# Four-layer GNN on one core: exponentials also in PSUM, softmax chain cut into pieces, message update pipelined

**Trace summary.** One profiled execution on the slowest core, in us unless ns is written; L12 is line 12 of the kernel. 1 busy time (PEld: TensorE's weight loads), 2 busy tenths in 40 slices (PEclk: granted clock), 3 DMA queues, 4 the chain that ended last, 5 costly groups with the idle time before them and its releaser, 6 DMA issues. The chain is left out here.

```text
span 3433.6 us, 57353 instructions
## 1 busy us (share of the span) xinstructions
PE 2542.9 (74%) x11170; PEld 1807.8 (53%) x11171; DVE 2358.7 (69%) x6774; ACT 1238.3 (36%) x2727; POOL 2190.6 (64%) x2233
## 2 busy tenths in 40 slices
PE   4779999964676665688888898888889636666661
PEld 3456666642454443466666676666666424444440
DVE  8766666644666666666666546777774448888888
ACT  2122222212333333566666453333333423333331
POOL 0067777737777774677777407777771367777774
PEclk8789999986877777799999999999999867777776
DMA  3145555544444443688888613333332044444441
GB/s 90 45 142 173 174 171 169 172 100 114 126 125 126 125 125 47 212 263 261 264 261 263 141 47 102 103 102 102 101 102 24 29 120 129 127 127 128 128 89 37
DMA packets 235559, 453.84 MB, mean 132 GB/s; under 512 B 49949, under 2 KB 149685, under 8 KB 235446
## 3 DMA queue, kind: packets, MB, share of 16 engines
q0 software_dynamic: 99840, 274.68, 30.6%
q1 hardware_dynamic: 135606, 178.02, 15.4%
HBM read 380.24 MB, written 72.28 MB: 132 GB/s over the span
## 5 line engine op out<-in xcount | busy, mean ns | idle before, releaser
L1664 DVE TENSOR_TENSOR acc<-acc,psum 128x256 f32 (+2 forms) x2080 | 877.5, 422 | 417.2 <-PE psum L1148 259.8
L1148 PE MATMUL psum<-G,onehot 128*128 128x256 f32 x2496 | 770.0, 404 | 147.4 <-DVE acc L1664 126.1
L1148 PEld LDWEIGHTS psum<-G,onehot 128*128 128x128 f32 x2496 | 426.0, 190 | 377.0 <-DVE acc L1664 277.5
L687 POOL DMA_INDIRECT G<-table_gcn,srcI x416 | 394.9, 949 | 304.5 <-DVEq L1620 175.0
L687 POOL DMA_INDIRECT G<-table_msg,srcI x416 | 394.8, 949 | 173.7 <-issue 87.4
L687 POOL DMA_INDIRECT G<-table_gate,srcI x416 | 407.0, 978 | 146.9 <-issue 89.2
L1302 PE MATMUL psum<-G,onehot 128*128 128x258 f32 (+1 forms) x576 | 229.5, 553 | 3.9 <-DVE G L1856 1.0
L1180 PE MATMUL psum<-w_gate,HT 128*128 128x256 f32 x832 | 218.8, 386 | 0.0
L687 POOL DMA_INDIRECT G<-table_heads,srcI x144 | 151.1, 1049 | 92.5 <-DMA table_heads<-H 48.9
L866 ACT ACTIVATE HT<-HT 128x512 f32<-128x512 f32 x104 | 65.5, 630 | 367.3 <-DVE HT L1673 367.3
L1996 DVE SCALAR_TENSOR_TENSOR G<-H,G 128x256 f32<-128x256 f32 x416 | 175.7, 423 | 31.7 <-issue 15.0
(11 more groups left out here) (313 smaller groups left out, 4989.4 us busy)
## 6 DMA issues: line engine op xcount, KB each, us to landing
H<-gate_rows SPq DMA_DIRECT2D x416, 128.0 KB
gate_rows<-HT SPq DMA_DIRECT2D x52, 512.0 KB
HT<-dloc_rows SPq DMA_DIRECT2D x52, 512.0 KB, 4.4
gate_rows<-Q SPq DMA_DIRECT2D x46, 512.0 KB
HT<-in_edge_attr SPq DMA_DIRECT2D x52, 128.0 KB
G<-table_gcn,srcI POOLq DMA_INDIRECT x416
G<-table_gate,srcI POOLq DMA_INDIRECT x416
G<-table_msg,srcI POOLq DMA_INDIRECT x416
```

The source lines that it names most:

```text
L687: pool.indirect_dma_start(out=places[b][:, k, 0:width], out_offset=None, in_=table, in_offset=bass.IndirectOffsetOnAxis(ap=srcI[:, step:st ...
L1148: nc.tensor.matmul(banks[4 + k % 2][:, 0:D], onehot[:, k, :], G[:, k, 0:D], start=True, stop=True).then_inc(ph("mm"), 1)
L1664: nc.vector.tensor_tensor(acc[:, bass.ds(reg, 1), 0:width], acc[:, bass.ds(reg, 1), 0:width], banks[sums_in[k % len(sums_in)]][:, 0:width] ...
```

**Starting point.**

- median of 3 runs: 3428.46 us (3425.68 to 3429.05)
- profiled execution: 3435.48 us, span 3433.6 us
- PE busy: 2542.9 us (74%)
- VectorE (DVE) busy: 2358.7 us (69%)
- ScalarE (ACT) busy: 1238.3 us (36%)
- GpSimd (POOL) busy: 2190.6 us (64%)
- granted TensorE clock, mean: 0.873 of full speed

**Task.**

```python
# layer 0, second half, and layer 3: softmax attention over the edges of a target
def attention(h, heads):                    # 1 head in layer 0, 8 heads of 32 in layer 3
    e = leaky_relu(a_src[src] + a_dst[dst], 0.2)
    m = segment_max(e, dst, n)
    e = exp(e - m[dst])
    alpha = e / (segment_sum(e, dst, n)[dst] + 1e-16)
    return segment_sum(h[src] * alpha[:, :, None], dst, n)

# layer 2: message passing with an update
messages = relu(concat([x[row], x[col]]) @ W_msg + b_msg)
aggregated = segment_sum(messages, col, n)
h = relu(concat([x, aggregated]) @ W_upd + b_upd)
out = layernorm(h) * gamma + beta
# every layer: h = relu(layernorm(x)); x = x + layer(h)
```

**Change tried.**

- Last attention pass (8 heads): the exponentials are written a second time, to PSUM bank 2, and the product that scales the gathered rows reads them there. Sums then use three PSUM banks in place of four.
- Both attention passes: the softmax chain of the next round is cut into some fifteen pieces, one between two adds, with waits moved ahead of the next piece. For the last round the chain is run by itself after the sums of the round before. The transposed one-hot of 8 heads moves from VectorE to ScalarE (Abs, then Relu). With 1 head VectorE builds the one-hot matrices singly with a tensor-scalar operation in place of four at a time with a tensor-tensor operation.
- Message pass: ScalarE makes the transposed one-hot from broadcast target numbers (Abs, Relu) and the TensorE transposes go. The update's product with a tile's own rows, and its bias, is done once per round inside the pass, and kept in `HT`.
- After the message pass: update, layer norm, residual add, next norm and the heads' product run as one software pipeline over the tiles, with norms in five parts.

```diff
-SUM_BANKS = (0, 1, 2, 3)
+SUM_BANKS = {1: (0, 1, 2, 3), HEADS: (0, 1, 3)}
...
+        weights_ps = PS[:, 2, 0:P]
...
-            with loop(1, TURNS) as it:
+                group(0, b, b == 0, 3)
+            with loop(1, TURNS - 1) as it:
                 for b in range(RING):
-                    group(it, b, False)
+                    group(it, b, False, 3)
+            for b in range(RING):
+                group(TURNS - 1, b, False, min(3, LEFT + RING - 1 - b))
             for b in range(LEFT):
-                group(TURNS, b, False)
+                group(TURNS, b, False, LEFT - 1 - b)
 
...
+                def target_onehots(g, reused):
+
+                    act.wait_ge(*ph.at("dloc_in", 16 * (g + 1)))
+                    if reused:
+                        act.wait_ge(*ph.at("ad_mm", 2 * g))
+                    nc.scalar.activation(onehot_T, dloc_T, ACT.Abs, bias=iota_col[:, 0:1], scale=-1.0).then_inc(ph("far"), 1)
+                    act.wait_ge(*ph.at("far", g + 1))
+                    nc.scalar.activation(onehot_T, onehot_T, ACT.Relu, bias=ones[:, 0:1], scale=-1.0).then_inc(ph("turned"), 1)
+
+                def exps(g, b, reused):
 
                     act.wait_ge(*ph.at("small", g + 1))
+                    if heads > 1:
+                        if reused:
+                            act.wait_ge(*ph.at("scaled", 4 * g))
+                        nc.scalar.activation(weights_ps, z_all[:, 0:n], ACT.Exp).then_inc(ph("ex"), 1)
...
-                    after = 2 if it is not TURNS else LEFT - 1 - b
                     if heads > 1 and after > 0:
+                        target_onehots(g + 1, True)
                         block_onehots(ROUND * g + ROUND, (2 * b + 2) % RING, not first_group)
                         block_onehots(ROUND * g + ROUND + GROUP, (2 * b + 3) % RING, True)
+                    if heads > 1 and after == 1:
+                        scores_of(g + 1, it + (b + 1) // RING, (b + 1) % RING, True)
                     if after > 0:
-                        exps(g + 1, (b + 1) % RING)
+                        exps(g + 1, (b + 1) % RING, True)
                         if heads == 1:
                             scales(g + 1, (b + 1) % RING)
-                    if heads > 1 and after > 1:
+                    if heads > 1 and after > 2:
                         scores_of(g + 2, it + (b + 2) // RING, (b + 2) % RING, not first_group)
...
-            def msg_evac(j, q):
-                act.wait_ge(*g3.at("oh_tr", 4 * j + 4))
-                nc.scalar.activation(onehotT_msg[:, (4 * q) % ROUND:(4 * q) % ROUND + 4, :],
-                                     banks[2].rearrange("p (k n) -> p k n", k=4), ACT.Copy).then_inc(g3("oh_evac"), 1)
+            def msg_onehotT(it, b, j, q, reused):
+
+                if q == 0:
+                    act.wait_ge(*g3.at("dloc_in", 16 * it + 16))
+                if reused:
+                    act.wait_ge(*g3.at("qmm", 4 * j - ROUND + 4))
+                place = onehotT_msg[:, 4 * q:4 * q + 4, :]
+                nc.scalar.activation(place, dlocT_msg[b][:, 4 * q * P:(4 * q + 4) * P].rearrange("p (k n) -> p k n", k=4),
+                                     ACT.Abs, bias=iota_col[:, 0:1], scale=-1.0).then_inc(g3("away"), 1)
+                act.wait_ge(*g3.at("away", j + 1))
+                nc.scalar.activation(place, place, ACT.Relu, bias=ones[:, 0:1], scale=-1.0).then_inc(g3("oh_evac"), 1)
+            def own_rows_in(it, reused):
+
+                if reused:
+                    act.wait_ge(*g3.at("own_mm", 2 * it))
+                nc.scalar.activation(HTs[:, 0, :, :].rearrange("p b c -> p (b c)"),
+                                     HT[:, bass.ds(it, 1), :, :].rearrange("p a b c -> p (a b c)"),
...
+            for s in range(NT + HEADS_AT + 1):
...
+                c = s - HEADS_AT
+                if 1 <= c < NT + 1:
+                    act.wait_ge(*n4b.at("tr", 2 * c))
+                    if c >= 3:
+                        act.wait_ge(*n4b.at("mm", 2 * c - 4))
+                    nc.scalar.activation(G[:, (c - 1) % 2, 0:D], banks[4 + (c - 1) % 2][:, 0:D], ACT.Copy).then_inc(n4b("ht"), 1)
+                if 0 <= c < NT:
+                    act.wait_ge(*n4b.at("rstd", [hi > c for lo, hi in FIVES].index(True) + 1))
+                    nc.scalar.activation(H[:, c, 0:D], X[:, c, :], ACT.Relu, bias=nmr[:, c:c + 1],
+                                         scale=rstd[:, c:c + 1]).then_inc(n4b("h"), 1)
+                b = s - NORM_AT
+                if 0 <= b < NT:
+                    act.wait_ge(*n4.at("rstd", [hi > b for lo, hi in FIVES].index(True) + 1))
+                    nc.scalar.activation(H[:, b, 0:D], H[:, b, 0:D], ACT.Identity, bias=nmr[:, b:b + 1],
+                                         scale=rstd[:, b:b + 1]).then_inc(n4("normed"), 1)
+                if s < NT:
+                    act.wait_ge(*n4.at("tr", 2 * s + 2))
+                    if s >= 2:
+                        act.wait_ge(*n4.at("mm", 2 * s - 2))
+                    nc.scalar.activation(HTs[:, s % 2, :, :].rearrange("p b c -> p (b c)"), banks[s % 2][:, 0:D],
+                                         ACT.Copy).then_inc(n4("ht"), 1)
+                if 2 <= s < NT + 2:
+                    act.wait_ge(*n4.at("sum", s - 1))
+                    nc.scalar.activation(H[:, s - 2, 0:D], H[:, s - 2, 0:D], ACT.Relu).then_inc(n4("row"), 1)
...
-                        nc.tensor.matmul(banks[SUM_BANKS[k % 4]][:, 0:D + w], onehot_b[(2 * b + k // GROUP) % RING][:, k % GROUP, :],
+                        if not (first_group and k < len(sums)):
+                            pe.wait_ge(*ph.at("added", ROUND * g + k - len(sums) + 1))
+                        nc.tensor.matmul(banks[sums[(ROUND * b + k) % len(sums)]][:, 0:D + w],
+                                         onehot_b[(2 * b + k // GROUP) % RING][:, k % GROUP, :],
                                          G_b[b][:, k, 0:D + w], start=True, stop=True).then_inc(ph("mm"), 1)
-                        if after > 0:
-                            if k == 4:
...
+                            if k == 9:
                                 maxima(g + 1)
-                    if after > 1:
+                    if after == 1:
+                        sources(g + 1, it + (b + 1) // RING, (b + 1) % RING, True)
+                        end_rows(g + 1)
+                        for half in range(2):
+                            targets(g + 1, tile_of, half, True)
+                        end_cols(g + 1)
...
-                def block_onehots(step, b, reused):
-
-                    if reused:
-                        dve.wait_ge(*ph.at("mm", step - RING * GROUP + GROUP))
-                    for k in (0, 4):
-                        nc.vector.tensor_tensor(onehot_b[b][:, k:k + 4, :], iota_row[:, :].unsqueeze(1).broadcast_to([P, 4, P]),
-                                                dloc[:, bass.ds(step + k, 4)].unsqueeze(2).broadcast_to([P, 4, P]),
-                                                ALU.is_equal).then_inc(ph("onehot"), 1)
-
-                def step_maxima(g, reused):
+                def step_onehot(g, b, k, reused):
+
+                    if reused and k % GROUP == 0:
+                        dve.wait_ge(*ph.at("mm", ROUND * g + k - 2 * GROUP))
+                    nc.vector.tensor_scalar(onehot_b[(2 * b + k // GROUP) % RING][:, k % GROUP, :], iota_row[:, :],
...
-                    nc.vector.tensor_tensor(rh, rh, G_b[b][:, 4 * q:4 * q + 4, D:D + heads].unsqueeze(3)
-                                            .broadcast_to([P, 4, heads, D // heads]), ALU.mult).then_inc(ph("scaled"), 1)
-
-                def rescale(g, reg, first_group):
+                    ex = weights_ps.rearrange("p (h k) -> p k h", h=heads)[:, 4 * q:4 * q + 4, :]
+                    nc.vector.tensor_tensor(rh, rh, ex.unsqueeze(3).broadcast_to([P, 4, heads, D // heads]),
+                                            ALU.mult).then_inc(ph("scaled"), 1)
...
-                    rescale(g, regs[0], first_group)
+                    ratios(g, first_group)
+                    if after > 1:
+                        step_forward(g + 1, True)
+                    rescale(g, regs[0])
+                    if after > 1:
+                        step_backward(g + 1, True)
                     if heads > 1:
                         scale(b, 1)
-                    elif after > 0:
-                        block_onehots(ROUND * g + ROUND, (2 * b + 2) % RING, not first_group)
+                    made()
                     for k in range(ROUND):
-                        add_step(ph, ROUND * g + k, k, regs[k], D + w, first_group and k == 0, SUM_BANKS)
+                        add_step(ph, ROUND * g + k, ROUND * b + k, regs[k], D + w, first_group and k == 0, sums)
+                        if heads == 1 and after > 0:
+                            step_onehot(g + 1, bn, k, not first_group or k >= GROUP)
+                        if after > 1:
```

(171 more changed lines are left out.)

228 lines of the change are left out of this document (114 added, 114 removed).

**After the run.** New time over old: 0.975, so faster.

The kernel after takes 3341.89 us (3338.36 to 3347.10), the kernel before 3428.32 us in the same comparison: ratio 0.975, 95% interval 0.9737 to 0.9763.

The account below looks back on a forecast made before the run. The prediction took GpSimd's gathers to pace both attention passes, with a 167 us gap of successive stages as largest term. Savings of 33 + 17 + 58 + 16 + 6 = 130 us took 3428 to 3298 us; predicted 3300, range 3250 to 3365.

Parts of the forecast that it names:

- Gathers back to back, held up by VectorE: Eight-head pass: scaling with two SBUF inputs delays gathers; weights from PSUM bring them to about 0.97 us, saving 33 us.
- strongest risk: Attention passes: scalings still disturb gathers and VectorE sets rounds of 24 us, not about 21.7; about 3475 us, slower 0.04.
- One-head pass: One-head attention pass: without tensor-tensor one-hots, gathers fall from 1.03 to about 0.98 us, saving 17 us.
- The pipeline over the tiles: Between message-pass and heads' gathers: stages run as one pipeline, 167 us becomes 105 to 110 us, saving 58 us.
- The last chain alone: End of both attention passes: earlier sums run beside the last gathers, about 8 us each, 16 us together.
- Message pass: Message pass: transposes go, but gathers are already nearly back to back; 6 us credited.
- The slow case: Attention passes: scalings still disturb, longer VectorE rounds cost 120 us and eat the pipeline's gain; about 3475 us, slower 0.04.

**Why the prediction was right, and where its terms were off.**

The forecast was 130 us less, 3300 us, range 3250 to 3365 us; measured were 3341.9 us, 86 us less by the medians and 96 us by the two profiles. The direction and the two largest mechanisms were right; the point was 42 us too low, and the range held because it reached 65 us above it. What made the kernel faster: the gap between message pass and eight-head pass shrank by 48 us, the eight-head pass by 32 us of gathers that VectorE no longer holds up, of which 8 came back at the end, and the one-head pass with its end by 22 us.

**Gathers back to back, held up by VectorE.** Said: gathers set the pace of both attention passes, and lose time where VectorE's scaling reads two SBUF operands; with weights in PSUM they fall from 1.05 to 0.97 us, worth 33 us. Measured: 1.044 and 0.964 us, and 32.5 us from first to last gather. With the scaling alone put back to SBUF the kernel took 3391.9 us, 50 us more, and the mean gather 1.137 us: the contention is shown. Those 50 us are the price of SBUF weights in the new chain, where scans stand right before the scaling, and not what PSUM weights brought. With PSUM weights alone in the kernel before gathers took 0.975 us, so they bring 0.068 us a gather, 28 us of GpSimd's time. Most of the other 5 us the prediction had not seen: the transposed one-hot, one VectorE operation a round that reads one tensor and a column from SBUF and writes 128 x 2048 bf16 numbers there, has a slow gather beside it too. In the kernel before 25 gathers beside it took together 7.6 us more than 0.947 us each. In the new kernel it runs on ScalarE, and the gathers beside the scans that stood ahead of it take 0.97 us on average in place of 1.24 us.

**What that step left out: VectorE stood just behind.** The 33 us were booked as if no other engine were near. Adding only the PSUM weights to the kernel before made the kernel no faster: 3442 us against 3428, since VectorE then filled 420 of 430 us and kept rounds of 21.8 us. The chain in pieces, with the transposed one-hot moved to ScalarE, freed VectorE, but with SBUF operands it made rounds of 23.1 us. Only both together gave 20.7 us. Since these rounds are longer than the gathers' 20.3 us, the sums fell 8 us further behind, and 8 us came back between the last gather and the end. The prediction named a VectorE that sets the pace as its strongest risk, with rounds of 24 us; it came in part, at 20.7 us. The reason is not among those that it gave. In five turns of its loop VectorE's next recorded instruction came 2.85 to 3.62 us after the branch, in the kernel before 0.23 to 0.26 us. Taken off, these 15 us leave rounds of 20.0 us, an estimate below the gathers' 20.3 us; no run removed them. Of the chain in pieces and the moved one-hot, which frees how much of VectorE was not tried apart.

**One-head pass.** Said: gathers from 1.03 to 0.98 us once the tensor-tensor one-hots go, 17 us (416 x 0.05 is 21 us; from the true mean of 1.024 us it is 18). Measured: 1.024 to 0.994 us, 12.6 us. With the tensor-tensor form put back into the new kernel gathers took 1.043 us and the pass 20 us more. The mechanism was right and the remainder too small by 0.014 us a gather. The trace shows where it lies: in this pass the transposed one-hot stayed on VectorE, and of the 19.5 us that the 416 gathers took beyond 0.947 us each, 17.9 us fall on the 25 gathers that ran beside it, with the last small operations before it. Two such rows, from the timeline of all engines of the kernel after:

```profile
891.56 0.71 DVE L1859 TENSOR_SCALAR HT<-HT,iota_col 128x2048 bf16<-128x2048 bf16 x1
891.58 1.60 POOL L701 DMA_INDIRECT G<-table_gat,srcI  x1 [0.30 <-PE psum L1356]
```

Moving it to ScalarE here too was not tried.

**The pipeline over the tiles.** Said: a gap of 167 us becomes 105 to 110 us. Measured: 117.8 us. The missing 10 us are ScalarE standing at the square root of a part until VectorE has its variance, 21.3 us over ten parts, with all of both engines' steps behind it; the two longest steps took 6.9 us in place of 2.7. With the square roots one step later that wait fell to 8.6 us and the gap to 107.6 us. With the stages run in turn the gap was 141.5 us, so overlap gives half of the gain and leaner stages, by elimination, the other half, which the prediction had not told apart.

**The last chain alone.** Said: 8 us in each of two passes, because the sums before it run beside the last gathers. This step failed for eight heads: in the one-head pass the stretch behind the last gather shrank by 10 us, of which 7 us returned when the chain was put back inside; in the eight-head pass the chain inside the round was 6 us faster (3335.6 us against 3341.9). The sums trail the gathers there by two rounds, and gathers end as round 23 begins, so the chain alone stands exposed. The two ends together gave 2 us in place of 16; the 8 us of VectorE's lag are in this figure too.

**Message pass.** Said: 6 us. Measured: 0.5 us. Taking transposes from TensorE could not shorten 416 gathers that already stood 1.27 us apart.

By terms: 33 + 17 + 58 + 16 + 6 = 130 said, 32.5 + 12.6 + 48.3 + 1.9 + 0.5 = 95.8 found in the profiles. The shortfall is 14 us in the two ends (last chains and VectorE's lag), 10 us in the square roots, and 10 us in the one-head gathers and the message pass. The slow case was also added up a little high: without both gather terms and with 120 us of longer rounds it comes to 3468 us, not 3475.

**What to carry to other kernels.**

When two engines pace a loop within a few per cent of each other, as gathers (21.6 us a round) and VectorE (21.8 us as soon as gathers are freed) did here, a saving on one is worth nothing until the other is cut too; before booking it, add the other engine's busy time and its short semaphore waits. An operand in PSUM can be worth a second write of it, since the scaling itself took the same time in the new kernel either way (1.20 us from SBUF, 1.19 us with PSUM) and the gathers beside it lost their delay. Look at every VectorE operation beside a slow gather, not only those with two SBUF inputs. In a software pipeline an operation that needs the end of another engine's step belongs one step later: here two more steps of lag cost less than the stalls that they removed. In these two passes running the last dependent chain alone paid only where the gathers, not the sums, were last.

**What the runs showed of the hardware beyond that.**

Contention runs both ways, and can be long. GpSimd starts 26 bias adds as soon as its last gather is out; in the kernel before with PSUM weights alone a VectorE operation on 128 x 16 numbers, elsewhere 0.17 us, took 18.21 us, from just before the 17.71 us run of these adds to its end. One operation of VectorE waited for a whole row of GpSimd's. That is more than the 14 us by which that kernel was slower than the kernel before. It is one event in one trace: in the kernel before the same adds took 22.66 us, the longest VectorE operation beside them 1.70 us. The page of the Trainium skill "SBUF — State Buffer", section "Who interferes with whom", says that issue order decides who blocks; here VectorE's instruction is recorded 0.46 us ahead of the first add and still lost. In the new kernel with the scaling put back to SBUF a gather recorded at 3015.30 us took 2.63 us in place of 0.95 us, while VectorE operations recorded at 3015.58 and 3015.91 us went ahead. So the order of recorded starts does not decide; which order the engines saw the traces do not tell.

The way back to the top of a loop can cost microseconds, and of two loops with nearly the same instructions one can have this cost and the other not. In the eight-head pass VectorE's next recorded instruction comes 0.23 to 0.26 us after the branch in the kernel before, and in that kernel with PSUM weights alone, where gathers are short too; so it was not hidden there behind the gathers. In the new kernel it is 2.85 to 3.62 us in five turns, and rounds of 23 us stand between rounds of 20 us. In the one-head pass both kernels pay 2.8 to 3.1 us. In each of the sixteen long gaps of the two kernels' attention passes a packet of the instruction queue q14 starts 0.9 to 1.8 us after the branch; in the six short ones there is none. The two pages count these packets (packets, MB, share of 16 engines' time), before and after:

```profile
q14 instruction: 87, 0.71, 0.1%
```

```profile
q14 instruction: 116, 0.95, 0.1%
```

Of the 29 more, 27 lie in the eight-head pass. That points to a VectorE that stands while instructions are fetched; no run tried it. Nor is it shown what in the change brought it about: a turn of the loop has 367 recorded VectorE instructions before and 362 after, so its length alone does not explain it.
